# Gate/up products of an int8 FFN beside attention: two of four token chunks by seven block products, with the activations spilled to DRAM

## The diff under test

Chunks 0 and 1 of a whole gate/up tile are taken together as a product of 2 x 2 blocks (gate and up rows by the two halves of the hidden axis, times those halves by the two chunks), which Strassen's scheme (Winograd's form) forms from seven block products in place of eight. A block product is 4 blocks x 2 parts = 8 matmuls. Chunks 2 and 3 keep eight, in the same order of jobs (`SUMS = (True, False)`). In both pairs the partial products now go to three PSUM banks per pair (`sum_bank`, and the shared `Y_BANK` and `Z_BANK`). ScalarE copies the shared ones out, and VectorE adds them to the other bank. GpSimd forms the sums of token blocks once (`token_sums`, 64 operations of 128x512) and the sums of weight blocks for every tile (`weight_sums`, 4 of 128x512). The high part of the weights is put on a grid by a bias (ScalarE) that VectorE takes off again, so that the sums are exact in fp16. The sums need room in SBUF: `act_q` keeps 6 slots in place of 22, the tiles 1 to 19 are stored to DRAM as they are made, and loaded back before the down projection: 3 of them into `act_q`, and 4 into the place of each chunk of `xn`, once its last reader is done. The first down projection goes over 13 of the tiles for all chunks and then over the other 8.

```diff
...
 W_UNIT = 8192.0
-X_UNIT = 1024.0
+GU_UNIT = 512.0
+GU_GRID = 1536.0
+X_UNIT = 256.0
...
+    KEPT = [NI - 1, NI, 1, 2, 3]
+    SPILLED = NI - 2
...
+        tx = sb("tx", [P, 2, 3, 2, HK, CH], F16)
+        act_q = sb("act_q", [P, 6, TOK], F16)
...
+        gu_w = sb("gu_w", [P, 2, 2, 2, KT, P], F16)
+        gu_hi = gu_w[:, :, 0, :, :, :]
+        gu_lo = gu_w[:, :, 1, :, :, :]
+        gu_s = sb("gu_s", [P, 2, 4, HK, P], F16)
...
+        def unit_count(n, p, add):
+            return 2 * n + (p + add - 2)
+        def job_number(n, p, e):
+            return 4 * n + (2 * p + e)
+        def sum_bank(par, p):
+            return (0 if par else 2) + p
+        T_STEPS = 16 * HK
...
+            def spill_tile(n, slot):
+                sp.wait_ge(q_ok, B * n + B)
+                sp.dma_start(spill[:, bass.ds(n - 1, 1), :].rearrange("p a s -> p (a s)"),
+                             act_q[:, slot, :]).then_inc(spilled[slot], 16)
+            def bring_back(i, dst, lo, hi):
+                sp.dma_start(dst, spill[:, lo - 1:hi - 1, :]).then_inc(back_ok[i], 16)
...
+            sp.wait_ge(t_step, T_STEPS)
+            sp.wait_ge(gu_ready, 2)
+            sp.dma_start(xn[:, 1, :, 0:HK, :].rearrange("p l k s -> p l (k s)"),
+                         t3_made.rearrange("p l k s -> p l (k s)")).then_inc(t3_ok, 16)
+            load_gate_up(3)
+            spill_tile(1, 1)
+            with sp.Fori(2, NI // 2 + 1) as pair:
+                load_gate_up(pair * 2)
+                spill_tile(pair * 2 - 2, 0)
+                load_gate_up(pair * 2 + 1)
+                spill_tile(pair * 2 - 1, 1)
...
+            sp.wait_ge(up0_ready, UNITS - 1)
+            bring_back(1, in_xn(0), 4, 8)
+            bring_back(2, in_xn(1), 8, 12)
...
+            sp.wait_ge(up0_ready, UNITS)
+            bring_back(3, in_xn(2), 12, 16)
+            bring_back(4, in_xn(3), 16, 20)
...
+            def token_sums(k):
+                base = 16 * k
+                def x(c, part, kt):
+                    return xn[:, c, part, kt, :]
+                def t(i, part):
+                    return tx[:, 0, i, part, k, :]
+                w0, w1, w2, w3 = (t_work[:, i, :] for i in range(4))
+                nc.gpsimd.tensor_tensor(w0, x(0, 0, k), x(0, 1, k), ALU.add).then_inc(t_step, 1)
+                nc.gpsimd.tensor_tensor(w1, x(1, 0, k), x(1, 1, k), ALU.add).then_inc(t_step, 1)
+                nc.gpsimd.tensor_tensor(w3, x(1, 0, HK + k), x(1, 1, HK + k), ALU.add).then_inc(t_step, 1)
+                pool.wait_ge(t_step, base + 2)
+                nc.gpsimd.tensor_tensor(w2, w1, w0, ALU.subtract).then_inc(t_step, 1)
+                pool.wait_ge(t_step, base + 3)
...
+            def weight_sums(n, par):
+                def w(g, half):
+                    return gu_hi[:, par, g, half * HK:(half + 1) * HK, :].rearrange("p k c -> p (k c)")
+                def made(i):
+                    return gu_s[:, par, i, :, :].rearrange("p k c -> p (k c)")
+                pool.wait_ge(off_ok, 2 * n)
+                nc.gpsimd.tensor_tensor(made(0), w(1, 0), w(1, 1), ALU.add).then_inc(s_step, 1)
+                nc.gpsimd.tensor_tensor(made(2), w(1, 0), w(0, 0), ALU.subtract).then_inc(s_step, 1)
+                pool.wait_ge(s_step, 4 * n - 3)
+                nc.gpsimd.tensor_tensor(made(1), made(0), w(0, 0), ALU.subtract).then_inc(s_step, 1)
+                pool.wait_ge(s_step, 4 * n - 1)
+                nc.gpsimd.tensor_tensor(made(3), w(0, 1), made(1), ALU.subtract).then_inc(s_step, 1)
+            pool.wait_ge(xhi_ok, 2 * TT)
+            pool.wait_ge(xlo_ok, 2 * TT)
+            for k in range(HK):
+                token_sums(k)
             for n in range(IT + HT):
                 reduce_max(n + QKV, 1 - n % 2)
+                if 1 <= n <= NI:
+                    weight_sums(n, n % 2)
...
+            def multiply(bank, w, x, start=False, flag=None, between=None):
+                for k in range(HK):
+                    for part in range(2):
+                        if flag is not None and k == HK - 1 and part == 0:
+                            pe.wait_ge(has_lo_ok, flag + 1)
+                        if between is not None and k == HK - 1 and part == 1:
+                            between()
+                        mm = nc.tensor.matmul(ps[:, bank, :], w[k], x[k][part], start=(start and k == 0 and part == 0),
+                                              stop=(k == HK - 1 and part == 1), skip_group_check=not start)
+                return mm
...
+            def gate_0(n, p, par):
+                a, b = sum_bank(par, p), Y_BANK
+                if p == 0:
+                    pe.wait_ge(off_ok, 2 * n)
+                if not isinstance(n, int):
+                    pe.wait_ge(inter_ok, 2 * unit_count(n, p, 0))
+                multiply(a, weights(par, 0, 0), tokens(2 * p, 0), start=True)
+                if not (isinstance(n, int) and p == 0):
+                    pe.wait_ge(part2_ok, unit_count(n, p, 0))
+                def low():
+                    if p == 0:
+                        load_flag(par)
+                    with pe.If_ne(tile_low[par], 0):
+                        pe.wait_ge(wlo_ok, 2 * n + (2 * QKV + 2))
+                        add_low(b, par, (weights(par, 0, 0, True), tokens(2 * p, 0)),
+                                (weights(par, 0, 1, True), tokens(2 * p, 1)))
+                multiply(b, weights(par, 0, 1), tokens(2 * p, 1), start=True, flag=n if p == 0 else None,
+                         between=low).then_inc(part2_ready, 1)
+            def up_1_first(n, p, par):
+                c, b = 2 * p + 1, Z_BANK
+                if not (isinstance(n, int) and p == 0):
+                    pe.wait_ge(part3_ok, unit_count(n, p, 0))
+                if p == 0:
+                    pe.wait_ge(s_step, 4 * n)
+                    if isinstance(n, int):
+                        pe.wait_ge(t_step, T_STEPS)
+                def low():
+                    with pe.If_ne(tile_low[par], 0):
+                        if SUMS[p]:
+                            if isinstance(n, int):
+                                pe.wait_ge(t3_ok, 16)
+                            add_low(b, par, (weights(par, 1, 0, True), tokens(c, 0)),
+                                    (weights(par, 1, 0, True), tokens(c, 1)), (weights(par, 1, 1, True), tokens(c, 1)))
+                        else:
+                            add_low(b, par, (weights(par, 1, 0, True), tokens(c, 0)),
+                                    (weights(par, 1, 1, True), tokens(c, 1)))
+                w, x = (weight_sum(par, 0), token_sum(p, 0)) if SUMS[p] else (weights(par, 1, 0), tokens(c, 0))
+                multiply(b, w, x, start=True, between=low).then_inc(part5_ready, 1)
+            def gate_1_first(n, p, par):
+                pe.wait_ge(gate0_ok, unit_count(n, p, 1))
+                if SUMS[p]:
+                    multiply(sum_bank(par, p), weight_sum(par, 1), token_sum(p, 1))
+                else:
+                    multiply(sum_bank(par, p), weights(par, 0, 1), tokens(2 * p + 1, 1), start=True)
+            def gate_1_second(n, p, par):
+                c, b = 2 * p + 1, Z_BANK
+                pe.wait_ge(part5_ok, unit_count(n, p, 1))
+                if SUMS[p]:
+                    with pe.If_ne(tile_low[par], 0):
+                        multiply(b, weight_sum(par, 0), token_sum(p, 0), start=True)
+                        add_low(b, par, (weights(par, 0, 0, True), tokens(c, 0)),
+                                (weights(par, 0, 0, True), tokens(c, 1)), (weights(par, 0, 1, True), tokens(c, 1)))
+                    mm = multiply(b, weight_sum(par, 3), tokens(c, 1))
+                else:
+                    def low():
+                        with pe.If_ne(tile_low[par], 0):
+                            add_low(b, par, (weights(par, 0, 0, True), tokens(c, 0)),
+                                    (weights(par, 0, 1, True), tokens(c, 1)))
+                    mm = multiply(b, weights(par, 0, 0), tokens(c, 0), start=True, between=low)
+                mm.then_inc(part3_ready, 1)
+            def up_1_second(n, p, par):
+                pe.wait_ge(gate1_ok, unit_count(n, p, 1))
+                if SUMS[p]:
+                    if isinstance(n, int):
+                        pe.wait_ge(t3_ok, 16)
+                    mm = multiply(sum_bank(par, p), weight_sum(par, 2), tokens(2 * p + 1, 0))
+                else:
+                    mm = multiply(sum_bank(par, p), weights(par, 1, 1), tokens(2 * p + 1, 1), start=True)
+                mm.then_inc(up1_ready, 1)
+            def up_0(n, p, par):
+                a, c = sum_bank(par, p), 2 * p
+                pe.wait_ge(up1_ok, unit_count(n, p, 1))
+                def low():
+                    with pe.If_ne(tile_low[par], 0):
+                        add_low(a, par, (weights(par, 1, 0, True), tokens(c, 0)), (weights(par, 1, 1, True), tokens(c, 1)))
+                if SUMS[p]:
```

(210 more changed lines are left out.)

392 lines of the change are left out of this document (202 added, 190 removed).

## The computation

```python
# x: (4, 512, 1024), D = 256; w_gate, w_up: (2752, 1024), w_down: (1024, 2752),
# all three ternary times one scale; everything float32
xn = (x - mean(x)) / sqrt(var(x) + 1e-5)                 # over the last axis
q, k, v = split(einsum('bsc,cf->bsf', xn, Wqkv) + bqkv)  # 3 times 256 columns
attn = softmax(einsum('bqd,bkd->bqk', q, k) / sqrt(256))
a = einsum('bqd,dc->bqc', einsum('bqk,bkd->bqd', attn, v), Wo) + bo
gate = einsum('bsh,ih->bsi', xn / 128, w_gate)
up = einsum('bsh,ih->bsi', xn / 128, w_up)
inter_q = trunc(clip(silu(gate) * up * 128, -128, 127)).astype(int8)
down = einsum('bsi,hi->bsh', inter_q.astype(float32), w_down)
f = trunc(clip(down * 128, -128, 127)).astype(int8)
out = x + a + f
```

## Where the time went without the edit

| | |
|---|---|
| time, median of 3 runs | 1009.68 us |
| profiled execution | 1010.02 us, span 1007.9 us |
| PE busy | 988.7 us (98%), 4864 matmuls |
| DVE busy | 630.2 us (63%) |
| ACT busy | 511.2 us (51%) |
| POOL busy | 23.3 us (2%) |
| chain that ended last | PE 95%, DVE 2%, ACT 1%, issue 1% |
| of it, gate/up matmuls (L495, L500) | 29% + 29% of the span |

### One profiled run, no edit

One profiled execution on the slowest core, in us unless ns is written; L12 is line 12 of the kernel. 1 busy time (PEld: TensorE's weight loads), 2 busy tenths in 40 slices (PEclk: granted clock), 3 DMA queues, 4 the chain that ended last, 5 costly groups with the idle time before them and its releaser, 6 DMA issues.

```text
span 1007.9 us, 13514 instructions
## 1 busy us (share of the span) xinstructions
PE 988.7 (98%) x4864; PEld 478.1 (47%) x4864; DVE 630.2 (63%) x1194; ACT 511.2 (51%) x726; POOL 23.3 (2%) x68
## 2 busy tenths in 40 slices
PE   7999999999999999999999999999999999999997
PEld 6556574644444444444444444444444444444443
DVE  7873735665555565555555555655555769888865
ACT  4542536475554444455555554444545565556642
POOL 0000000000000000000000000000000000000000
PEclk9999999999999999999999999999999999999999
DMA  7120201011110011111111100111111144444421
GB/s 281 40 84 1 83 0 35 9 44 43 43 43 3 39 42 42 42 42 42 42 42 42 42 18 24 42 42 42 42 43 64 66 166 158 147 146 146 146 95 42
DMA packets 14730, 64.25 MB, mean 64 GB/s; under 512 B 1888, under 2 KB 3168, under 8 KB 9568
## 3 DMA queue, kind: packets, MB, share of 16 engines
q1 hardware_dynamic: 14688, 63.65, 17.9%
HBM read 55.25 MB, written 8.39 MB: 63 GB/s over the span
## 4 chain that ended last, share of the span: by engine, by line
PE 95%; DVE 2%; ACT 1%; issue 1%; DMA 0%; SPq 0%; ACTq 0%
PE ps L495 29%; PE ps L500 29%; PE ps L576 14%; PE ps L551 4%; PE ps L372 2%; PE ps L420 2%; PE ps L374 2%; PE ps L376 2%; PE ps L399 2%; PE ps L385 1%; PE ps L389 1%; PE ps L387 1%; PE ps L342 1%; PE ps L353 1%; PE ps L357 1%; PE ps L362 1%
## 5 line engine op out<-in xcount | busy, mean ns | idle before, releaser
L495 PE MATMUL ps<-xn,gu_hi 128*128 128x512 f16 x1376 | 521.5, 379 | 1.3 <-issue 1.3
L500 PE MATMUL ps<-xn,gu_hi 128*128 128x512 f16 x1376 | 521.5, 379 | 0.0
L495 PEld LDWEIGHTS ps<-xn,gu_hi 128*128 128x128 f16 x1376 | 134.6, 98 | 164.7 <-issue 2.8
L500 PEld LDWEIGHTS ps<-xn,gu_hi 128*128 128x128 f16 x1376 | 134.6, 98 | 161.9
L888 DVE SCALAR_TENSOR_TENSOR sig<-ps,descale,sig 128x512 f32<-128x512 f32 x84 | 62.9, 749 | 144.8 <-ACT sig L1208 144.8
L576 PE MATMUL ps<-act_q,xn 128*128 128x512 f16 x672 | 150.1, 379 | 3.1 <-ACT sgn L1180 1.7
L1208 ACT ACTIVATE sig<-ps,descale 128x512 f32<-128x512 f32 x84 | 56.9, 677 | 152.4 <-PE ps L500 152.4
L576 PEld LDWEIGHTS ps<-act_q,xn 128*128 128x128 f16 x672 | 65.4, 98 | 83.1 <-issue 2.8
L1177 ACT ACTIVATE mag<-sig 128x512 f32<-128x512 f32 (+1 forms) x88 | 55.4, 629 | 91.0 <-DVE sig L888 87.6
L871 DVE TENSOR_SCALAR rnd<-mag 128x512 f32<-128x512 f32 (+1 forms) x120 | 51.1, 426 | 74.0 <-ACT mag L1177 73.7
L878 DVE SCALAR_TENSOR_TENSOR sgn<-tmp,sgn 128x512 f16<-128x512 f32 (+1 forms) x120 | 83.0, 692 | 4.1
(11 more groups left out here) (126 smaller groups left out, 938.0 us busy)
## 6 DMA issues: line engine op xcount, KB each, us to landing
gu_in<-w_gu SPq DMA_DIRECT2D x21, 1024.0 KB, 4.8
xn<-w_down SPq DMA_DIRECT2D x7, 1408.0 KB, 6.5
act_q<-x_tok SPq DMA_DIRECT2D x16, 512.0 KB, 5.5
xn<-x_feat SPq DMA_DIRECT2D x8, 1024.0 KB, 5.7
out<-gu_hi SPq DMA_DIRECT2D x16, 256.0 KB, 2.4
out<-gu_lo SPq DMA_DIRECT2D x16, 256.0 KB, 2.1
act_q<-w_qkv SPq DMA_DIRECT2D x3, 1024.0 KB, 10.4
gu_in<-w_down SPq DMA_DIRECT2D x1, 1024.0 KB, 4.8
```

The costliest lines, as they stand in the source:

```text
L495: nc.tensor.matmul(dst, gu_hi[:, par, g, k, :], xn[:, c, 0, k, :], start=(k == 0), stop=False)
L500: mm = nc.tensor.matmul(dst, gu_hi[:, par, g, k, :], xn[:, c, 1, k, :], start=False, stop=(k == KT - 1))
```

## Expected

The prediction took TensorE to bound the kernel in the gate/up stretch, busy 483.39 of 484 us. It summed 1009.7 - 36.3 + 4 + 2 + 5 = 984 us, with a range of 976 to 1004 us.

## Measured

New time over old: 1.0279, so slower.

| | before | after |
|---|---|---|
| median | 1009.4 us (4 runs) | 1037.26 us (1036.81 to 1038.08, 4 runs) |
| ratio to before | | 1.0279, 95% interval 1.0261 to 1.0296 |
| profiled execution | 1010.02 us, span 1007.9 us | 1038.08 us, span 1036.2 us |
| PE matmuls | 4864 | 4696 |

What follows compares the result with a forecast made beforehand.

Steps and rivals of the forecast that it cites:

- What the change removes: Gate/up tiles: 8 matmuls fewer per whole tile, 168 in all at 0.216 us on TensorE's path, saving 36.3 us.
- The stall of 0.2 us per tile, 4 us in all: Gate/up tiles: VectorE's additions between dependent matmuls on shared banks stall TensorE 0.2 us per tile, 4 us in all.
- The branches cost nothing before, so nothing now: Before gate/up matmuls: TensorE lost only 1.3 us in all despite a branch per tile; no cost was added for branches.
- GpSimd's token sums, 2 us: Beside attention: GpSimd's 64 token sums run while VectorE is busy 18.11 of 25 us; 2 us allowed.
- The loads back, 5 us: After the last tiles: loading activations back takes some 45 us, partly hidden by the 13-tile passes; 5 us of waiting.
- The way to the other side: Gate/up tiles: VectorE and waits stretch over a quarter, period about 28 us, end near 1025 us; slower overall had 0.09.

## Looking back

### Why the prediction was wrong

The forecast was 984 us (976 to 1004), faster at 0.88. The kernel takes 1037.26 us. In the forecast's own terms, with what the traces show in the place of its additions: 1009.4 - 36.3 + some 42 in the gate/up stage + some 23 behind it = 1038 us, where it had 4, 2 and 5.

**The main cause.** It is that GpSimd's sums of weight blocks, four of 128x512 per tile, lengthen the loops that run from tile to tile through VectorE, ScalarE and GpSimd, until these and not TensorE set the period of a gate/up tile. With the sums cut to 2 columns, and everything else kept, the kernel took 1000.3 us in place of 1037.3, and a typical tile 25.9 us in place of 27.65: without them the gate/up stage is nearly as forecast. They act in two ways. They slow VectorE's two passes over the weight errors from 1.28 to 2.17 us each. And they put ordinary operations between GpSimd's all-reduces: the all-reduce that makes the flag, by which TensorE learns whether a tile has a low part, starts 5.7 to 6.4 us after the last of them, 3.5 us after its own input is ready (0.1 us in the kernel before). With the flag made by an ordinary copy it followed its input by 0.06 us, the tile fell to about 27.2 us and the kernel to 1021.0 us; the rest of the loss per tile then stood at an addition of VectorE that lies behind the slowed passes. For the slowing, the Trainium skill, "SBUF — State Buffer", section "Who interferes with whom", says that a VectorE instruction with two SBUF inputs contends with a GpSimd instruction that reads SBUF; the passes have two, and the trace agrees (2.17 against 1.28 us). It shows the other way too: of GpSimd's sums the one that began inside the first pass took 2.14 us, and the two before it 1.16 us each.

**What the change removes: right.** 168 matmuls at 0.216 us are 36.3 us of TensorE's work. But with the eighth product put back, and all else of the change kept, the kernel took 1037.1 us, the same. They were on the path of the kernel before; in the changed kernel their room is filled by waiting.

**The stall of 0.2 us per tile, 4 us in all: the step that failed.** It was 1.75 us in a typical tile and, with a first wait of 3.5 us and two tiles of over 29 us, some 42 us over the stage. The estimate came from busy shares: VectorE at about 21 of 25.9 us. That share was read rightly, 380.63 of 484 us is 79%. But a share under 1 doesn't say that the queue is in time. Each of VectorE and ScalarE takes the pair before and the weights of the next tile in one fixed order, so that an early wait delays all behind it. The chain around a tile, from one flag to the next, was 10 us of TensorE and then 17.5 us of VectorE, ScalarE and GpSimd one after the other: 27.65 us, with TensorE 94% busy beside it.

**The branches cost nothing before, so nothing now: only where the flag is early.** TensorE had lost 1.3 us with a branch in every tile. With the flag late it ran dry in every tile, once for the flag (18.8 us in all) and again during two register loads of 0.3 us each, with one matmul queued to cover them (14.2 us). With the flag in time both were gone.

**GpSimd's token sums, 2 us: about nothing.** In the first stretch of an attention batch TensorE was busy 24.53 us, as before (24.54), with GpSimd at work beside it, and it loaded the flag of the first gate/up tile at 223.4 us, where the kernel before came to its own at 223.2.

**The loads back, 5 us: near for the loads, far short for that part of the kernel.** From the last gate/up tile's flag to the end the kernel took 230.8 us before and 253.5 us after. Loading a sixteenth of the four 2 MB loads gave 7 us alone and 4.7 us beside the 2-column sums, of which 4.5 and 3.9 us lay in that part. So some 19 us of it are not the loads', and the forecast had no term for them. That is why the kernel with the 2-column sums and the short loads together is still at 995.65 us, some 22 us over 1009.4 - 36.3 = 973.1 us. Its trace shows gaps of 1.3 and 5.3 us in the last gate/up jobs, where ScalarE splits the first down weights before it copies the partial product that TensorE's next wait rests on; 6 us in front of the second down projection; TensorE's clock at its lower level behind such gaps (in the changed kernel 14 matmuls in 5 us in place of 23); and, in the gate/up stage, 3.8 us at the flag of the second tile. No run took these away, so they are read, not tested.

**The way to the other side** named in the forecast, VectorE and its waits stretched by GpSimd's sums to a period of 28 us, was the right mechanism. Slower by over 0.2% had a chance of 0.09 in all. It was tied to VectorE and its waits growing by more than a quarter. That was stricter than needed: VectorE's load came out nearly as forecast (21.7 us per tile), and 1.8 us more in two passes that lie in the chain, with 3.5 us in front of the all-reduce, were enough. The 28 us were met: 559.3 us for 20 tiles.

Left open: how the loss parts between VectorE's slower passes and the late all-reduce. Making the flag in another way is worth 16 us, taking the long sums away 37 us, and the two overlap.

### What to carry to other kernels

Work taken from the engine that bounds a kernel is worth no more than the distance to the next loop that can set its pace. Before crediting it, follow that loop through the other engines in their queue order, with the durations that the operations have beside each other, and compare its length with the new period. On GpSimd, let ordinary operations end well before an awaited all-reduce (5.6 us before its input was enough here), or make the flag by an ordinary copy. More instructions of work between a late flag and the branch on it should cover the register loads; no run tried that. Look also at the hand-over to the next stage: here it cost more than the forecast had for all that the change adds.

### What the runs showed of the hardware

- GpSimd took 5.7 to 6.4 us from the end of an ordinary operation to the start of the next all-reduce in all 21 tiles of the changed kernel, and 5.8 to 6.1 us in those of the kernel with 2-column sums; from an ordinary operation to an ordinary copy only the wait for its input showed.
- VectorE's scalar_tensor_tensor of 128x1024 with both inputs in SBUF took 1.28 us alone and 2.17 us beside GpSimd's sums; of GpSimd's sums of 128x512 the one that began inside such a pass took 2.14 us, the two before it 1.16 us each.
- A load of one value from SBUF into a TensorE register took 0.3 us, two of them 0.7 us of idle TensorE when only one matmul was queued.
- After gaps of 5.3 and 3.7 us TensorE's granted clock was 0.55 and 0.50 over the following 5 us, about half speed, where it was 1.00 over the gate/up stretch. Within the tiles nine matmuls took 2.12 us behind gaps of 0.97 and 0.70 us, and 3.80 us in one tile behind gaps of 1.24 and 0.69 us.
